# A decoder layer on one core: gating, expert scatter and expert matmuls moved inside the attention iterations, and another order table for iterations 1 to 13

## The edit

The token tiles are cut otherwise: entries 0 to 13 (1400 rows) make 11 tiles (10 full, one of 120 rows), which take the slots; entries 14 and 15 make two dense tiles of 100 rows. The slot tiles become 29. Each of the first ten tiles is loaded, normalised and gated in the iteration after its last row was stored (iterations 3 to 14, one tile in each of ten of them), and its normalised rows go to DRAM; the eleventh tile and the ranking of the experts (`RT`, `RE`, `RP`) are in iteration 14. In iteration 15, whose table is now its own, GpSimd loads the normalised rows again and scatters them (`SC`, 22 indirect DMAs) between the steps of the cross attention; the weights of experts 0 to 2 are loaded straight into the place where they are turned. Iteration 16 runs the slot tiles step by step (`ST` turns one, `SM` multiplies it), with the rest of the last attention and the late tiles' norm and routing between them; slot tiles now come ahead of all dense ones. Iterations 1 to 13 take `MIDDLE_STEPS` in place of `STEPS`: the same pieces in another order.

```diff
-EARLY = 10
-ROUTE_STEP = 15
-LATE = TT - EARLY
-SLOT_TILES = 2 * EARLY + E - 1
-DENSE_FIRST = 2
+EARLY = 11
+EARLY_ROWS = B * L - 2 * L
+LATE = 2
+TILES = EARLY + LATE
+SLOT_TILES = (2 * EARLY_ROWS + E * (P - 1)) // P
...
+GATE_EXTRA = {11: ["FS10"], 12: ["FN10"], 14: ["FX10"], 15: ["FL10"], 16: ["RT00", "RE0"], 17: ["RT01"], 18: ["RT02"],
+              19: ["RT03", "RP"]}
+LAST_STEPS = [
+    ["low3a", "A0", "max_A0", "low3b", "FW00", "FW01", "FW02", "FW03"],
+    ["B0", "max_B0", "FW10", "FW11", "FW12", "FW13"],
+    ["MX0", "PV3", "FR"],
+    ["T0a", "exp0a", "scale_heads"],
+    ["T0b", "exp0b", "SC0", "high0a", "TT"],
+    ["A1", "max_A1", "low0a", "high0b", "FW20", "FW21", "FW22", "FW23"],
+    ["B1", "max_B1", "low0b", "TP"],
+    ["MX1", "SC1", "FW30", "FW31", "FW32", "FW33"],
+    ["T1a", "exp1a", "PV0", "SC2"],
+    ["T1b", "exp1b", "high1a", "FW40", "FW41", "FW42", "FW43"],
...
+    ["T3a", "exp3a", "PV2", "SC7"],
+    ["T3b", "exp3b", "high3a", "high3b", "SC8", "SC9", "SC10"],
+]
+END_EXTRA = {2: ["PV3", "scale_heads"], 5: ["TT"], 6: ["TP"], 9: ["FS12"], 10: ["FN12"], 11: ["FX12"], 12: ["FL12"],
+             13: ["RT10", "RE1"], 14: ["RT11"], 15: ["RT12"], 16: ["RT13"]}
+END_STEPS = [["low3a", "low3b", "ST0", "ST1"]] + [
+    ([f"ST{j + 2}"] if j + 2 < SLOT_TILES else []) + [f"SM{j}"] + END_EXTRA.get(j + 1, []) for j in range(SLOT_TILES)]
+MIDDLE_STEPS = [
+    ["low3a", "X1T", "CX0", "A0", "low3b", "max_A0", "CX1", "SQ"],
+    ["B0", "max_B0", "SK", "rotate_q"],
+    ["MX0", "CX2", "CX3", "CX4", "rotate_k", "exp0a", "CX5"],
+    ["T0a", "PV3"],
+    ["T0b", "high0a", "SS0", "SS1", "scale_heads", "exp0b", "shift0", "shift1", "bias_x", "self_exp0",
+     "max_A1", "SV"],
+    ["A1", "low0a", "max_B1", "CV0"],
+    ["B1", "high0b", "CV1", "low0b", "TT", "CK0"],
+    ["MX1", "self_sum0", "CV2", "SS2", "SS3", "self_scale0"],
+    ["T1a", "exp1a", "CK1", "shift2", "SP0"],
+    ["T1b", "shift3", "exp1b", "self_scale1", "self_exp1", "high1a", "self_sum1", "TP", "self_scale2",
+     "max_A2", "SP1"],
+    ["A2", "CK2", "self_scale3", "low1a", "CK3", "high1b", "max_B2", "SP2"],
+    ["B2", "PV0", "low1b", "SP3", "CV3"],
+    ["MX2", "CV4", "SO"],
+    ["T2a", "exp2a", "exp2b", "CK4"],
+    ["T2b", "max_A3", "CK5"],
+    ["A3", "OP", "high2a", "high2b", "low2a"],
+    ["B3", "stats_mid", "max_B3", "CK6", "norm_mid", "CV5", "low2b"],
+    ["MX3", "X2T", "bias_mid", "exp3a", "stats_x", "PV1"],
+    ["T3a", "CQ", "high3a", "norm_x"],
+    ["T3b", "exp3b", "CK7", "split_cq", "PV2", "high3b"],
+]
+def steps_of(n):
+    if n == B - 1:
+        return LAST_STEPS
+    if n == B:
+        return END_STEPS
+    every = [list(step) for step in
+             (moved(STEPS, "TP", 7) if n == B - 2 else MIDDLE_STEPS if 1 <= n else STEPS)]
+    for t in range(EARLY - 1):
+        if turn(t) == n:
+            for h, name in ((2, "FS"), (3, "FN"), (5, "FX"), (7, "FL")):
+                every[h].append(f"{name}{t}")
...
-        ORDER = ([("dense", e, t) for e in range(DENSE_FIRST) for t in range(EARLY, TT)] +
-                 [("slots", j, None) for j in range(SLOT_TILES)] +
-                 [("dense", e, t) for e in range(DENSE_FIRST, E) for t in range(EARLY, TT)])
-        AHEAD = 2
+        ORDER = ([("slots", j, None) for j in range(SLOT_TILES)] +
+                 [("dense", e, t) for e in range(E) for t in range(EARLY, TILES)])
...
+        def pe_slots(pe, j):
+            if j < 4:
+                pe.wait_ge(exp_done, 2 * GROUPS * B)
+            else:
+                pe.wait_ge(slot_out, j - 3)
+            if j == 0:
+                pe.wait_ge(experts_ready, 1)
+            pe.wait_ge(chunk_out, its[B].done(f"ST{j}"))
+            e = pe.value_load(expert_i[0:1, j:j + 1], min_val=0, max_val=E - 1)
+            split3(pe, psum[:, j % 4, 0:D], ...).then_inc(slot_ready, 1)
...
+        def end_loads(sp, it):
+            all_scattered(sp)
+            sp.wait_ge(chunk_out, its[B - 1].done("FW33"))
+            for j in range(4):
+                load_slots(sp, j)
...
-                if n == B and h == LAST_STEP:
-                    for t in range(EARLY):
-                        pool_scatter(pool, t)
-                    for t in range(EARLY, TT):
-                        ffn_norm(pool, it, t)
```

More of the change, by code:

```diff
@@ new lines, with tile_rows, turn, moved @@
+EARLY_ROWS = B * L - 2 * L
+LATE = 2
+TILES = EARLY + LATE
+SLOT_TILES = (2 * EARLY_ROWS + E * (P - 1)) // P
+SLOTS = SLOT_TILES * P
+def tile_rows(t):
+    if t < EARLY:
+        return t * P, min(P, EARLY_ROWS - t * P)
+    return EARLY_ROWS + (t - EARLY) * L, L
+def turn(t):
+    return (sum(tile_rows(t)) - 1) // L + 2
+def moved(steps, name, to):
+    return [[c for c in step if c != name] + ([name] if h == to else []) for h, step in enumerate(steps)]
+GATE_EXTRA = {11: ["FS10"], 12: ["FN10"], 14: ["FX10"], 15: ["FL10"], 16: ["RT00", "RE0"], 17: ["RT01"], 18: ["RT02"],
+              19: ["RT03", "RP"]}
@@ new lines, in steps_of @@
+def steps_of(n):
[9 more added lines that the diff above has]
+                every[h].append(f"{name}{t}")
+    extra = GATE_EXTRA if n == B - 2 else {2: ["FG0"], 7: ["BV0", "BV1"]} if n < 0 else {}
+    for h, names in extra.items():
+        every[h] += names
+    return every
@@ L119 @@
+    [f"ST{j}" for j in range(SLOT_TILES)])
+FFN_KINDS = ("FS", "FN", "FX", "FL", "FG", "FW", "FR", "RT", "RE", "RP", "SC", "ST", "SM", "BV")
 class Iteration:
@@ L283, in build_layer @@
         late_space = arena[:, 2 * KD * LCP:4 * KD * LCP]
[L284 to L287, removed]
         y_kept = sb("y_kept", [P, 4, D])
[L289 to L295, removed]
+        early_T = y_kept[:, 2].bitcast(F16).rearrange("p (s k t) -> p s k t", s=2, k=KD)
+        late_T = [r.rearrange("p (s k t) -> p s k t", s=2, k=KD)
+                  for r in (split_qk[:].rearrange("p a k l -> p (a k l)")[:, 0:2 * KD * L], late_space[:, 0:2 * KD * L])]
+        xT3 = [early_T if t < EARLY else late_T[t - EARLY] for t in range(TILES)]
+        y = [y_kept[:, t % 2] if t < EARLY else (x_in_all, b_so_all)[t - EARLY][0:L] for t in range(TILES)]
+        y_norm = [y_kept[:, t % 2] if t < EARLY else x_norm[t - EARLY][0:L] for t in range(TILES)]
+        y_again = [y_kept[:, (t + 3) % 4] for t in range(EARLY)]
+        raw_space = {"c": c_flat[:, 0:KD * D], "T": cT[:].rearrange("p k s c -> p (k s c)").bitcast(F32)[:, 0:KD * D],
+                     "v": cv_all[0].bitcast(F32)[:, 0:KD * D]}
+        raw_home = (None, None, None, "c", "T", "v", "T", "v")
+        raw_e = [(bank[:, e * KD * 2 * D:(e + 1) * KD * 2 * D].bitcast(F32) if raw_home[e] is None else
+                  raw_space[raw_home[e]]).rearrange("p (o h) -> p o h", o=KD) for e in range(E)]
+        xn_dram = nc.dram_tensor("xn_scratch", (EARLY * P, D), F32, kind="Internal").ap()
         xs_dram = nc.dram_tensor("xs_scratch", (SLOTS, D), F32, kind="Internal").ap()
@@ L327, in build_layer @@
         expert_i = sb("expert_i", [1, SLOT_TILES], mybir.dt.int32)
[L328 to L333, removed]
+        after_probs = prob[:].rearrange("p i n -> p (i n)")
+        gT_tok = after_probs[0:E, 0:TILES * P].rearrange("e (t p) -> e t p", t=TILES)
+        e_bias = after_probs[0:E, TILES * P:TILES * P + D]
+        g_loaded, e_bias_loaded, gates_zeroed = sem("g_loaded"), sem("e_bias_loaded"), sem("gates_zeroed")
+        y_loaded = [sem(f"y_loaded{t}") for t in range(TILES)]
+        y_stored = sem("y_stored")
+        again_loaded = [sem(f"again_loaded{i}") for i in range(4)]
+        e_loaded = [sem(f"e_loaded{e}") for e in range(E)]
         f_bn, f_stats, f_half, f_rstd, f_norm = (sem(n) for n in ("f_bn", "f_stats", "f_half", "f_rstd", "f_norm"))
@@ L379, in dense_count @@
             return sum(o[0] == "dense" for o in ORDER[:i + 1])
[L381 to L387, removed]
+        GATES_AT = SLOT_TILES + 1
+        BIAS_FROM = len(ORDER) - TILES
+        BIAS_ORDER = tuple(range(EARLY, TILES)) + tuple(range(EARLY))
         def bias_at(i):
             n = i - BIAS_FROM
-            return n if 0 <= n < TT else None
+            return n if 0 <= n < TILES else None
         def store_sum(sp, t):
+            at, n = tile_rows(t)
             sp.wait_ge(sum_done, t + 1)
-            sp.dma_start(out.rearrange("b l d -> (b l) d")[t * P:(t + 1) * P], part_sum[:, t % 4])\
+            sp.dma_start(out.rearrange("b l d -> (b l) d")[at:at + n], part_sum[0:n, t % 4])\
               .then_inc(sum_stored[t % 4], 16)
@@ L400, in load_slots, with store_slots, all_scattered @@
             sp.dma_start(slots[:, j % 4], xs_dram[j * P:(j + 1) * P]).then_inc(slots_loaded[j % 4], 16)
-        def ffn_sync(sp):
[L403 to L412, removed]
+        def store_slots(sp, j):
+            sp.wait_ge(slot_out, j + 1)
+            sp.dma_start(ys_dram[j * P:(j + 1) * P], slots_out[:, j % 4]).then_inc(slots_stored[j % 4], 16)
+        def all_scattered(engine):
+            for i in range(4):
```

(168 more changed lines are left out.)

246 lines of the change are left out of this document (119 added, 127 removed).

## The computation

```python
x = x + self_attention(layernorm(x))          # 16 heads, rotary, causal over 100 tokens
x = x + cross_attention(layernorm(x), ctx)    # 100 queries x 722 keys per batch entry
y = layernorm(x)
gates = softmax(y @ gate_w.T + gate_b)        # (1600, 8)
top_gates, top_idx = top_k(gates, 2)
expert_out = einsum('bsh,eoh->bseo', y, expert_w) + expert_b
x = x + (take(expert_out, top_idx) * top_gates).sum(axis=2)
```

## Baseline

| what | value |
|---|---|
| time, median of 3 (lowest to highest) | 1348.55 us (1347.22 to 1349.49) |
| profiled execution, its time | 1345.71 us |
| its span, first to last instruction | 1344.0 us |
| TensorE busy | 1219.1 us (91%) |
| VectorE busy | 835.3 us (62%) |
| ScalarE busy | 642.9 us (48%) |
| GpSimd busy | 725.3 us (54%) |
| mean granted TensorE clock | 0.963 of full speed |

### One profiled run, no edit

The page is one execution under the profiler, slowest core; times in us unless marked ns, Lnnn a source line. Parts: engine busy times, 40 slices in busy tenths (PEclk is TensorE's granted clock), DMA queues, the critical chain, the costliest instruction groups (busy, mean ns, idle before and its releaser), DMA issues.

```text
span 1344.0 us, 43383 instructions
## 1 busy us (share of the span) xinstructions
PE 1219.1 (91%) x19183; PEld 805.2 (60%) x19183; DVE 835.3 (62%) x1458; ACT 642.9 (48%) x942; POOL 725.3 (54%) x686
## 2 busy tenths in 40 slices
PE   4789899999999999999999999999997844688898
PEld 4456667675767667676757676766765642344433
DVE  4657576777767686767776776768575863311155
ACT  4236465646555554656465555555564632032300
POOL 1436566575757666665757575766665616200041
PEclk8799999999999999999999999999998866699999
DMA  8010601101010101010010101010103334234364
GB/s 288 1 41 2 252 9 42 39 11 47 3 48 2 48 2 48 9 42 24 26 41 9 47 3 48 2 48 4 47 9 112 104 109 158 71 110 141 126 204 145
DMA packets 43429, 84.74 MB, mean 63 GB/s; under 512 B 3293, under 2 KB 14869, under 8 KB 43245
## 3 DMA queue, kind: packets, MB, share of 16 engines
q1 hardware_dynamic: 40044, 71.48, 16.3%
q0 software_dynamic: 3200, 10.49, 2.3%
HBM read 56.00 MB, written 25.95 MB: 61 GB/s over the span
## 4 chain that ended last, share of the span: by engine, by line
PE 82%; DMA 4%; DVE 4%; POOL 3%; issue 3%; ACT 2%; SPq 1%; ACTq 0%; DVEq 0%; POOLq 0%
PE psum L273 53%; PE psum L832 7%; PE psum L930 6%; PE psum L915 5%; DMA prob<-xs_scratch 3%; PE psum L850 2%; PE psum L809 2%; PE psum L801 1%; POOL xs_scratch L638 1%; DMA bank<-in_L_attn_Wv 1%; PE psum L456 1%; DVE c_most L1158 1%; PE psum L765 1%; PE psum L817 1%; DVE xT L1073 1%
## 5 line engine op out<-in xcount | busy, mean ns | idle before, releaser
L1336 POOL TENSOR_TENSOR bank<-prob,bank 128x1200 f16<-128x1200 f32 x128 | 314.9, 2470 | 206.7 <-ACT bank L1019 206.7
L1158 DVE TENSOR_REDUCE c_most<-psum 100x4 f32<-100x1444 f32 x128 | 211.5, 1653 | 20.8 <-PE psum L915 18.7
L273 PE MATMUL psum<-bank,cT 128*128 128x512 f16 (+1 forms) x864 | 198.6, 379 | 0.0
L273 PE MATMUL psum<-cT,bank 128*128 128x361 f16 x1152 | 195.9, 321 | 0.0
L1010 ACT ACTIVATE prob<-psum 128x1200 f32<-128x1200 f32 x128 | 150.0, 1172 | 60.6 <-PE psum L930 56.4
L1019 ACT ACTIVATE bank<-prob 128x1200 f16<-128x1200 f32 x128 | 151.6, 1197 | 1.5
L273 PEld LDWEIGHTS psum<-cT,bank 128*128 128x128 f16 x1152 | 105.9, 99 | 65.1 <-issue 3.5
L273 PEld LDWEIGHTS psum<-bank,cT 128*128 128x128 f16 (+1 forms) x864 | 85.2, 101 | 88.0 <-issue 4.1
L1001 ACT ACTIVATE cv<-psum 128x512 f16<-128x512 f32 x96 | 57.4, 598 | 153.5 <-PE psum L273 151.9
L1126 DVE SCALAR_TENSOR_TENSOR bank<-psum,b_part,bank 128x361 f16<-128x361 f32 x128 | 74.4, 591 | 86.7 <-ACT bank L991 86.7
L991 ACT ACTIVATE bank<-psum,b_part 128x361 f16<-128x361 f32 x128 | 72.1, 563 | 108.6 <-PE psum L273 108.6
(11 more groups left out here) (225 smaller groups left out, 2009.6 us busy)
## 6 DMA issues: line engine op xcount, KB each, us to landing
c_raw<-in_ctx SPq DMA_DIRECT2D x16, 960.0 KB
xs_scratch<-y_kept SPq DMA_DIRECT2D x1, 6912.0 KB, 21.6
prob<-xs_scratch SPq DMA_DIRECT2D x27, 256.0 KB, 2.8
ys_scratch<-bank SPq DMA_DIRECT2D x27, 256.0 KB, 2.0
cT<-in_L_ffn_expert_w SPq DMA_DIRECT2D x4, 1024.0 KB, 5.4
cv<-in_L_ffn_expert_w SPq DMA_DIRECT2D x4, 1024.0 KB, 5.5
x_in<-in_x SPq DMA_DIRECT2D x16, 200.0 KB
x_scratch<-x_out SPq DMA_DIRECT2D x16, 200.0 KB
```

The lines of the kernel that those rows point to most:

```text
L273: last = pe.matmul(out_ap, a(pa), b(pb), start=(i == 0 and j == 0), stop=(i == len(pairs) - 1 and j == 2))
L1158: dve.tensor_reduce(c_most[:, hf], score[0:L, :, 0:HC], AXIS.X, ALU.max).then_inc(max_done, 1)
L1336: pool.tensor_tensor(prob16[o % 2][:, (2 + part) * PT:(3 + part) * PT], prob[:, part], prob16[o % 2][:, part * PT:(part + 1) * PT], ALU.su ...
```

## Expected

TensorE was taken to bound the middle, serial waits the part from about 1030 us; 25 + 11 + 21 - 7 + 5 + 18 + 2 - 10 - 2 - 6 = 57, some 6 more from the clock, about 63 us less: 1286 us, between 1266 and 1308.

## Timing with the edit

The edit saved 4.0% of the run time.

The changed kernel took 1294.05 us (median of four runs, 1292.72 to 1295.97) against 1347.88 us for the kernel before beside it: a ratio of 0.9603, 95% interval 0.9584 to 0.9622, so 54 us less. A later comparison on other runs gave 1293.32 us and 0.9618 (0.9586 to 0.965). The profiled execution took 1295.97 us with a span of 1294.2 us, 49.8 us less than the span before.

A forecast was written before the change was run, and what follows sets the result against it.

The forecast's parts named there:

- Scatters and late norms off the path, with 6 us still exposed: Before the expert products: twenty scatters (25 us) and late tiles' norms (some 11 us) go; last scatters, first slot loads expose 6.
- Expert products: After the last attention: fewer dense products save 21 us, two more slot tiles cost 7, prompter loads save 5, clock some 6.
- the dense products' part: In the expert products: 24 dense products of 2.7 us become 16, which saves 21 us.
- The pace of the slot tiles: In the expert products: a slot tile every 3.55 us instead of 3.76, as loads no longer wait behind stores; some 5 us saved.
- The clock: Going into the slot tiles: TensorE's clock stays up, saving some 6 us more.
- The last attention iteration falls from some 80 to 62 us: Iteration 15: sheds gating and routing, saving near 18 us, though weight turning stays and GpSimd gets 22 scatters of about 1.3 us.
- Gating in full iterations costs 10 us, routing 2 us, and the new table gives back 2 us: Before the last attention: gating costs some 10 us over eleven tiles, routing in iteration 14 costs 2, the new table saves 2.
- The gating's part: In full iterations: about 0.5 us per tile for logits and as much for turning, some 10 us over eleven tiles.
- The routing's: In iteration 14: routing costs 2 us.
- The table: New order of pieces: no fewer changes between 32-row and full-row blocks, given 2 us of gain in all.

## Review

### Why the prediction was right in its sum and wrong in two of its steps

The forecast was 1286 us, between 1266 and 1308, and faster; measured were 1294.05 us. Main cause of the gain: the serial work between the last attention and the expert products, 20 scatters and three late tiles' normalising, gating and routing, was taken into other work. Last maximum to first product fell from 60.7 to 25.5 us, 35 us. With all scatters put back behind the last subtractions the kernel took 1318.84 us, 25 us more. The second part, 28.5 us, is in the expert products themselves: 181.8 us became 153.3. Against both stand 18.6 us more ahead of the last attention iteration.

- **Scatters and late norms off the path, with 6 us still exposed (expected 30 us).** Right in kind, and larger: from the last exponential to the first expert product it took 44.8 us before and 4.5 after, 40 us less. The last subtractions and the last group's product, 8 us in front of the scatters before, went under the slot tiles as well, which the forecast had not counted as a gain.
- **Expert products (expected: 21 us for eight dense products fewer, 7 us back for two more slot tiles, 5 us for prompter loads, 6 us for the clock; 25 us in all).** The total was 28.5 us, and the dense products' part about 22. Two terms were mis-sized. The pace of the slot tiles is not 3.55 us but 3.03, because turning and product follow each other without any wait, 0.44 and 2.59 us. That is 0.71 us for each of 27 tiles, 19 us and not 5. The clock gave nothing here and not 6 us: after a stretch at 0.70 of full speed the first slot product ran at half clock and took 2.5 us more than the later ones, and before, the first four dense products had lost 2.1 us. Some 5 us of the late attention's and late tiles' matmuls now stand between the slot tiles, which had no price in the forecast.
- **The last attention iteration falls from some 80 to 62 us (expected 18 us). This step failed.** From its first maximum to its last exponential it took 81.9 us before and 78.6 after, 3 us less. Between 1112.3 and 1126.9 us the last group's first half of turned scores and the product behind it took 14.6 us, while twelve scatters ran beside them. With those twelve scatters left out the same work took 3.2 us, the iteration 68.5 us by the same marks, and the kernel 1283.87 us. The prediction had counted GpSimd's time for the scatters but nothing that they do to TensorE. Even with all 22 scatters put behind the iteration it took 66.8 us, so about 5 us of the miss have another cause, which stays open. The forecast also took TensorE to be busy for less than half of that iteration, from a window that ran on into the scatters behind it; in the iteration itself TensorE was busy for 55.3 of 81.9 us.
- **Gating in full iterations costs 10 us, routing 2 us, and the new table gives back 2 us (net 10 us). This step failed too.** It was 18.6 us. The gating's part of it, iterations 1 to 13, was 9.5 us, near the forecast. The routing's was not: iteration 14, in which two tiles are gated (some 2 us at the same price), grew by 8.2 us. Its VectorE operations of 0.25 us took 1.0, 2.1 and 2.4 us while GpSimd subtracted; the last two ended 0.1 us after GpSimd's two subtractions of 2.45 us each. Moved to where GpSimd is idle or done, they took 0.25 us again except one, and iteration 14 fell from 72.9 to 66.4 us, the kernel from 1293.32 to 1289.66 us. This agrees with the Trainium skill, "SBUF — State Buffer", section "Who interferes with whom": a VectorE instruction with two inputs in SBUF contends with a GpSimd instruction that reads SBUF, and the loser waits. With two of the four routing stages moved, VectorE's maximum, which reads PSUM, started at 1042.19 us beside the same subtractions and kept its usual 1.66 us.
- **The table.** The forecast counted no fewer mode changes in it and gave it 2 us. Put alone into the kernel before, it gave a ratio of 0.9996 (0.9978 to 1.0013); in the trace it removed twelve waits of 0.4 us on VectorE, which were not looked for. With the old table the changed kernel took 1289.41 us. That the new table costs some 4 us in this kernel is what the traces say; the times' intervals (0.955 to 0.9615, against 0.9584 to 0.9622) do not settle it. The nine waits of 0.5 us that it has beside the gating are not the reason, as the old table has waits of nearly the same sum; most of the 4 us is in TensorE's busy time, and the cause stays open.
- **The sum.** That it came within 8 us is in part luck: the way to the first product gave 10 us more than forecast and the expert products 3.5 us more, against 15 us too little in the last attention iteration, 9 us too much in front of it, and 4 us at the end of the kernel that had no term.

### What to carry to other kernels

Work that stands alone at the end of a kernel is worth moving under other work, but ask what it does to its new neighbours: the twenty scatters took 25 us alone, and twelve of 22 cost TensorE 11 us of slow issue inside the attention. A small VectorE operation with two inputs in SBUF lasted here until the GpSimd subtraction that it met had ended, so its place counts for more than its size. A table tuned for one set of pieces need not be the better one after pieces are added; look at TensorE's waits again, one by one, and at both tables' waits before one of them is called the cause.

### What was not expected of the hardware

Beside a run of indirect scatters from GpSimd, TensorE issued one to three matmuls every 0.7 to 1.4 us, with nothing that the profile shows to wait for. The DMA queues of the changed kernel from 1111 to 1125 us (queue: packets, MB, share of 16 engines):

```profile
q0 software_dynamic: 820, 2.61, 52.5%
q1 hardware_dynamic: 279, 0.51, 13.1%
q8 instruction: 1, 0.02, 0.4%
```

With twelve scatters left out, and the reloads that wait for them moved away, the scatters' traffic and the slow issue are both gone. The reloads' transfers are not needed for it. From 1118 to 1124 us of the changed kernel one queue alone moved packets, the scatters', and neither a reload nor an instruction packet moved:

```profile
q0 software_dynamic: 378, 1.23, 63.1%
```

In these 6 us TensorE still paused for 0.4 to 1.2 us between one and three matmuls, and ScalarE's exponential over the scores that were done at 1119.1 us did not start before 1124.67. Whether GpSimd's own work or the transfers do it was not tried, and how they reach two other engines stays open. The Trainium skill, "SBUF — State Buffer", section "Who interferes with whom", says that DMA never contends with a compute engine. That is said of the memory's ports; here the matmuls that were issued kept their 0.21 to 0.34 us, and what was slow was their issue.
